# Attention output turned by VectorE and stored by DMA with its dimensions on rows, in place of TensorE transposes and a gather by head

## The chip, the cores and the metric

One core of a Trainium2 chip runs the whole program in one launch. The metric is the time of one execution in device microseconds: 1343.61 us is the median of three executions of the kernel before (1341.55 to 1344.13 us).

Names used below: TensorE (PE in the profile, its weight loads PEld), VectorE (DVE), ScalarE (ACT), GpSimd (POOL) and SyncE (SP), which issues all DMAs of this kernel. PSUM is the memory that TensorE writes; it has eight banks, called `ps[:, 0]` to `ps[:, 7]`.

## The reference

A block of two layers on x of shape (2, 2048, 256): `x = x + LN(attention(LN(x)))`, then `x = x + LN(ffn(LN(x)))`. What the change touches is the end of the attention:

```python
at = jax.nn.softmax(sc, axis=-1)                  # sc: (2, 16 heads, 2048, 2048)
out = jnp.einsum('bhqk,bhkc->bhqc', at, vv)       # 16 dimensions per head
out = jnp.transpose(out, (0, 2, 1, 3)).reshape(B, T, d)
return _project(_exp_map(mu, out @ Wo.T))
```

The feed-forward layer mixes each token with the one before it, and computes `sigmoid(xr @ Wr.T) * (relu(xk @ Wk.T)**2 @ Wv.T)`.

## The kernel before

Every engine has a program of its own, written out by hand in its final order; engines meet through semaphores, and an engine that waits holds up all that stands behind it in its program. There are 32 heads (16 for each of 2 batches). For one head all 2048 queries are taken at once, in 4 chunks of 512, and the keys go by in 16 key blocks (`kb`) of 128.

A head, on TensorE (`head`, L1288): for each key block `scores` (L1243) writes the scores of two halves of the queries to banks 0 to 3. ScalarE takes the exponential of each half (L555, one instruction of 128x1024 from PSUM; 32 for a head). `weigh` (L1254) multiplies the exponentials with the values of the head (16 dimensions, a column of ones for the denominator, zeros up to 32 columns). The four query chunks go to the four groups of 32 rows of bank 6 or 7: row `32*c + i` is dimension i of chunk c, row `32*c + 16` its denominator, and the columns are 512 queries. A head's last `weigh` stands in key block 0 of the next head. In key blocks 3 to 10 `group_scores` (L1195) makes, ahead of time, products from which VectorE finds the shift of the next head (`max_groups`, L804, a maximum over 128x1024 for each pair); `group_scores` of one pair waits until the maximum of the pair before is taken. `turn_max` and `shift_rows` finish the shift, and SP writes it into the queries by four small DMAs (`set_shift`, L251).

What happens to the sum of a head before the change: VectorE copies the bank to SBUF (`copy_out`, L906); TensorE transposes it in four 128x128 blocks back into the bank (`turn_out`, L1266), one each in key blocks 2, 12, 13 and 14 of the next head (`TURNS_AT`); VectorE then divides (`divide`, L910: a reciprocal, L914, and a multiply, L917) and writes tokens on rows, head by head, to `o_heads`. The projection with Wo needs the 256 dimensions on rows. So GpSimd first gathers 16 heads into tokens of 256 dimensions, chunk by chunk (`gather`, L363, four instructions a chunk), TensorE transposes them (`turn_attention`, L1273, eight blocks), VectorE (`turned`, L939) or ScalarE (`out_vT`, L563) copies them to SBUF, and `out_product` (L1279) multiplies, 16 matmuls a chunk.

The projection of the first batch (chunks 0 to 3) stands inside the last head: in its even key blocks up to 6 a `turn_attention`, in its odd ones up to 7 an `out_product`. VectorE takes its results (L952), their statistics, the map back to the sphere (`exp_map`, L868) and the clip (`clip_rows`, L896). The last head's `copy_out` and `divide` stand behind that in VectorE's program, then `out_norm` (L962, small dependent steps on 128x16), `attention_norm` (L1002, 16 instructions at L998), sums and statistics, and `to_tokens` for the feed-forward layer. Two of the sums go to GpSimd (`residual`, L389), behind its gathers. The second batch (chunks 4 to 7) is projected after the last head: TensorE has the products of chunks 4 to 6, then `turn_tokens(0)` for the feed-forward layer, then chunk 7. ScalarE takes the results (`out`, L568: copy out and row norms), two chunks before it answers the norm's square root (`token_norm(0)`), two after.

SP's queue in a head: `refill` (12 DMAs, the keys and queries of a later head), then `set_shift` of the next head.

Of the kernel before, what the change touches and what calls it, by code (L numbers as in the profile page):

```python
# [28 lines left out]
P = 128  # L29
# [34 lines left out]
TURNS_AT = (2, 12, 13, 14)  # L64
# [15 lines left out]
def sandwich(nc, x, wq, wk, wv, wo, wr, wkf, wvf, mus, ident, headsum, sign, diag, out):  # L80
    with ExitStack() as ctx:
# [3 lines left out]
        def sem(name):  # L85
# [25 lines left out]
        o_heads = y_sb[:, :, :].rearrange("p a b -> p (a b)").rearrange(by_head, g=HEADS, k=KB)  # L111
# [28 lines left out]
        oT = square[:, 0:2, :]  # L140
        rden = sb("rden", [P, 2, CB, QC])
# [33 lines left out]
        s_scores, s_exp, s_pv, s_oT, s_otr, s_rden, s_out = map(  # L175
            sem, ("s_scores", "s_exp", "s_pv", "s_oT", "s_otr", "s_rden", "s_out"))

        e_token, e_tr, e_trc, e_wo, e_woc, e_ss = map(sem, ("e_token", "e_tr", "e_trc", "e_wo", "e_woc", "e_ss"))
# [37 lines left out]
        def _(sp):  # L216
# [43 lines left out]

            def batch_stored(b):
# [49 lines left out]
        def _(pool):  # L311
# [50 lines left out]

            def gather(c, first=0, heads=H):  # L363

                b, cc = c // BC, c % BC
                for j in range(CB):
                    last = nc.gpsimd.tensor_tensor(
                        token[:, c % 2, j, first * DH:(first + heads) * DH].rearrange("p (h i) -> p h i", h=heads),
                        o_heads[:, b * H + first:b * H + first + heads, cc * CB + j, :],
                        one_col[:, :].unsqueeze(2).broadcast_to([P, heads, DH]), ALU.mult)  # L370
                return last


            pool.wait_ge(s_out, H)
            for c in range(BC):
                after(pool, e_tr, c - 1)
                gather(c).then_inc(e_token, 1)
            pool.wait_ge(s_out, HEADS - 1)
            for c in range(BC, BC + 2):
                pool.wait_ge(e_tr, c - 1)  # L380
                gather(c, 0, H - 1)
            pool.wait_ge(s_out, HEADS)
            for c in range(BC, BC + 2):
                gather(c, H - 1, 1).then_inc(e_token, 1)
            for c in range(BC + 2, CHUNKS):
                pool.wait_ge(e_tr, c - 1)
                gather(c).then_inc(e_token, 1)
# [1040 lines left out]
```

## Time and profile before

| | us |
|---|---|
| median of three executions | 1343.61 |
| the profiled execution | 1342.83 |
| its span, first to last instruction | 1341.0 |
| TensorE busy in the span | 1212.6 (90%) |
| ScalarE busy in the span | 1147.6 (86%) |
| VectorE busy in the span | 650.5 (49%) |
| GpSimd busy in the span | 124.7 (9%) |

Stages in the span: up to about 174 us norms, projections and the first shift; 174 to 1179 us the 32 heads, about 30.7 us each, the last one longer because the projection of the first batch stands in it; 1179 to about 1209 us the end of the attention; from there the feed-forward layer. All times below are in us from the start of the span, durations in us unless marked ns. The busy time of an engine says how long it worked, not whether the end waited for it: that is read from what stands in brackets behind an instruction, the idle time of its engine just before it and what ended it.

### The profile page before, as it was taken

To read this page: it belongs to the slowest core of one execution; us is meant where nothing else is said; L and a number is where in the kernel's file an instruction comes from. 1 tells how busy PE (TensorE), PEld (TensorE's weight loads), DVE (VectorE), ACT (ScalarE), POOL (GpSimd) and SP (SyncE) were. 2 spreads that over 40 slices of the span, in tenths; PEclk is the share of its full clock that TensorE was granted. 3 is DMA by queue.
4 is the path that set the end of the run, shared out by engine and by line. 5 is a ranking of instruction groups with operands and counts; after the bars stand their busy time and mean duration, and the time that the engine had idled before them with its cause. 6 is when DMAs were issued, how large, how long until landed. Compare 5 with 4: busy or idle time off the path is not lost.

```text
span 1341.0 us, 20323 instructions
## 1 busy us (share of the span) xinstructions
PE 1212.6 (90%) x7776; PEld 376.4 (28%) x7776; DVE 650.5 (49%) x1148; ACT 1147.6 (86%) x1390; POOL 124.7 (9%) x138
## 2 busy tenths in 40 slices
PE   0998989999999999999999999999999999878894
PEld 0543412222222222222222222222222223446563
DVE  6663433433444444334334444443343344598987
ACT  3564489999999999999999999999999998647572
POOL 2233310000000000000000000000000010130113
PEclk9998989999999999999999999999999999989998
DMA  5223210011000000000101000000101100000003
GB/s 182 53 72 100 65 33 25 24 34 30 30 26 24 24 24 24 24 24 24 34 30 30 27 24 24 24 24 24 25 24 34 31 7 1 1 0 1 1 16 110
DMA packets 33192, 44.90 MB, mean 33 GB/s; under 512 B 6727, under 2 KB 25031, under 8 KB 33095
## 3 DMA queue, kind: packets, MB, share of 16 engines
q1 hardware_dynamic: 33095, 43.61, 11.0%
q8 instruction: 61, 1.00, 0.3%
q14 instruction: 36, 0.29, 0.1%
HBM read 30.87 MB, written 12.58 MB: 32 GB/s over the span
## 4 chain that ended last, share of the span: by engine, by line
ACT 33%; issue 26%; PE 25%; DVE 13%; POOL 1%; SPq 1%; DMA 1%; ACTq 0%; DVEq 0%; POOLq 0%
ACT work L555 30%; PE ps L1262 9%; PE ps L1250 6%; PE ps L1151 3%; PE ps L1144 3%; DVE stats L671 3%; PE ps L1270 2%; DVE work L1037 1%; DVE v_sb L998 1%; DVE y_sb L998 1%; DVE y_sb L715 1%; DVE v_sb L900 1%; PE ps L1137 1%; DMA k_parts<-parts 1%; PE ps L1171 1%
## 5 line engine op out<-in xcount | busy, mean ns | idle before, releaser
L555 ACT ACTIVATE work<-ps 128x1024 f32<-128x1024 f32 x1024 | 969.6, 1022 | 32.3 <-PE ps L1250 23.9
L1262 PE MATMUL ps<-work,v_head 128*32 128x512 f32 x4096 | 547.6, 607 | 0.1
L807 DVE TENSOR_REDUCE group_max<-ps 128x2 f32<-128x1024 f32 x248 | 304.1, 1226 | 265.3 <-PE ps L1185 265.3
L1250 PE MATMUL ps<-q_two,k_two 64*128 64x512 f16 x1408 | 274.2, 389 | 29.8 <-ACT work L555 20.7
L1250 PEld LDWEIGHTS ps<-q_two,k_two 64*128 64x128 f16 x1408 | 67.3, 93 | 361.6 <-ACT work L555 316.5
L1250 PE MATMUL ps<-parts 64*128 64x512 f16 x640 | 124.6, 386 | 9.2 <-ACT work L555 6.5
L1262 PEld LDWEIGHTS ps<-work,v_head 128*32 128x32 f32 x4096 | 80.7, 108 | 123.8 <-issue 122.8
L335 POOL TENSOR_TENSOR v_head<-v_sb,one_col 128x256 f32<-128x256 f32 x32 | 19.5, 612 | 901.8 <-PE ps L1262 901.8
L914 DVE RECIPROCAL rden<-ps 128x16 f32<-128x16 f32 x32 | 8.2, 258 | 172.2 <-PE ps L1270 172.2
L1185 PE MATMUL ps<-group_sums,q_two 63*128 63x512 f16 x352 | 70.6, 379 | 7.2 <-DMA q_two<-q_parts 5.4
L1250 PEld LDWEIGHTS ps<-parts 64*128 64x128 f16 x640 | 30.9, 92 | 159.6 <-ACT work L555 140.9
L1137 PE MATMUL ps<-ident_sb,token 128*128 128x128 f32 x192 | 28.2, 295 | 49.3 <-DVE token L769 34.3
L464 ACT ACTIVATE square<-work 120x512 f32<-120x512 f32 x32 | 20.1, 627 | 49.6 <-DVE work L777 49.6
L908 DVE COPY square<-ps 128x512 f32<-128x512 f32 x32 | 22.1, 691 | 67.0 <-PE ps L1262 67.0
L341 POOL TENSOR_TENSOR parts<-work,parts 120x512 f16<-120x512 f32 x32 | 37.4, 1168 | 111.6 <-ACT parts L468 111.6
L1270 PEld LDWEIGHTS ps<-ident_sb,square 128*128 128x128 f32 x128 | 17.4, 139 | 103.6 <-issue 101.5
L1151 PE MATMUL ps<-work,w_kf 128*128 128x512 f32 x64 | 34.4, 688 | 10.1 <-DVE work L1037 10.1
L777 DVE TENSOR_SCALAR work<-ps 120x512 f32<-120x512 f32 x32 | 21.9, 689 | 43.7 <-PE ps L1151 43.7
L1270 PE MATMUL ps<-ident_sb,square 128*128 128x128 f32 x128 | 40.7, 326 | 1.2 <-DVE square L908 1.2
L815 DVE TENSOR_SCALAR shift_row<-ps 16x128 f16<-16x128 f32 x32 | 8.9, 279 | 67.6 <-PE ps L1207 67.6
L1137 PEld LDWEIGHTS ps<-ident_sb,token 128*128 128x128 f32 x192 | 23.5, 151 | 58.7 <-issue 39.6
L428 ACT ACTIVATE sc_sd<-sc_var,ln_eps 128x16 f32<-128x16 f32 (+2 forms) x9 | 2.7, 303 | 36.8 <-DVE sc_var L687 35.0
(148 smaller groups left out, 949.9 us busy)
## 6 DMA issues: line engine op xcount, KB each, us to landing
k_two<-k_parts SPq DMA_DIRECT2D x44, 128.0 KB
x_sb<-in_x SPq DMA_DIRECT2D x8, 512.0 KB, 8.3
out<-y_sb SPq DMA_DIRECT2D x8, 512.0 KB, 2.9
q_parts<-parts SPq DMA_DIRECT2D x16, 240.0 KB, 2.4
k_parts<-parts SPq DMA_DIRECT2D x16, 240.0 KB, 2.4
k_two<-k_parts SPq DMA_DIRECT2D x44, 64.0 KB
q_two<-q_parts SPq DMA_DIRECT2D x44, 64.0 KB
k_two<-k_parts SPq DMA_DIRECT2D x44, 60.0 KB
```

The lines of the kernel that those rows point to most:

```text
L341: nc.gpsimd.tensor_tensor(parts[0:SR, t, 1, :], clipped[0:SR, t, :], parts[0:SR, t, 0, :], ALU.subtract).then_inc(s_p1, 1)
L555: nc.scalar.activation(probs[:, (m * KB + kb) % RING, half * 2 * CT:(half + 1) * 2 * CT].rearrange("p (a q) -> p a q", a=2), ps[:, half * ...
L671: last = nc.vector.bn_stats(stats[:, c * CB + j, :], src[:, c * CB + j, first:D])
L807: nc.vector.tensor_reduce(group_max[:, m % 2, j:j + CB + 1:CB], ps[:, 4:6, :], AX_X, ALU.max).then_inc(s_gmax, 1)
L998: last = nc.vector.tensor_scalar(dst(j), src[:, blk, :], sc[shift][:, blk:blk + 1], sc[scale][:, blk:blk + 1], ALU.subtract, ALU.mult)
L1137: last = nc.tensor.transpose(ps[:, 4 + k, j * P:(j + 1) * P], token[:, par, j, k * P:(k + 1) * P], ident_sb[:, :])
L1144: last = nc.tensor.matmul(ps[:, bank, (j % 2) * D:(j % 2 + 1) * D], left[:, k, j * P:(j + 1) * P], w[:, k, :], start=(k == 0), stop=(k == ...
L1151: last = nc.tensor.matmul(ps[0:rows, bank, :], w[:, k, dt * rows:(dt + 1) * rows], right[:, k, :], start=(k == 0), stop=(k == KT - 1))
L1185: return nc.tensor.matmul(ps[:, bank, :], qT[m % 3][rows, q0:q0 + P], group_sums[rows, :], start=True, stop=True)
L1250: last = nc.tensor.matmul(ps[:, half * 2 + n, :], kT[m % 3][rows, kb * P:(kb + 1) * P], qT[m % 3][rows, half * CT:(half + 1) * CT], start= ...
L1262: last = nc.tensor.matmul(ps[c * VW:(c + 1) * VW, 6 + m % 2, :], v_head[:, m % 2, kb, :], probs[:, (m * KB + kb) % RING, c * CT:(c + 1) * ...
L1270: nc.tensor.transpose(ps[:, 6 + m % 2, j * P:(j + 1) * P], oT[:, m % 2, j * P:(j + 1) * P], ident_sb[:, :]).then_inc(s_otr, 1)
```

## The change

The head's sum stays with dimensions on rows. `divide` now takes the bank as soon as the last `weigh` of the head is done: VectorE transposes it in squares of 32x32 (`nc.vector.transpose`, 128x512, from PSUM to SBUF), which puts the queries of each square on rows; it takes the reciprocal of the 16 denominators of a row and multiplies, both in SBUF; and it transposes back (128x512, SBUF to SBUF) into one of two buffers. It waits for a semaphore after each of the four steps. SP then stores the head by four DMAs of 16 rows x 512 columns (32 KB) into `o_dims`, where the 256 dimensions of a chunk lie on 2 x 128 rows, as `out_product` reads them. Gone are `copy_out`, `turn_out`, `gather`, `turn_attention`, `turned` and `out_vT`. In VectorE's program `divide` stands where `copy_out` stood, ahead of the head's maxima; in SP's queue `store_out(g - 3)` stands between `refill(g)` and `set_shift(g - 1)`.

```diff
-        o_heads = y_sb[:, :, :].rearrange("p a b -> p (a b)").rearrange(by_head, g=HEADS, k=KB)
+        o_dims = y_sb[:, :, :].rearrange("p (c j) d -> p c (j d)", c=CHUNKS).rearrange("p c (k t) -> p c k t", k=KT)
...
-        oT = square[:, 0:2, :]
-        rden = sb("rden", [P, 2, CB, QC])
+        o_head = square[:, 0:2, :]
+        o_turned = square[:, 2, :]
+        o_tokens = o_turned.rearrange("p (j i) -> p j i", i=VW)
+        rden = sb("rden", [P, KB])
...  SP
+            def store_out(g):
+                sp.wait_ge(s_out, g + 1)
+                b, h = g // H, g % H
+                row = h % (P // DH) * DH
+                for c in range(QC):
+                    sp.dma_start(o_dims[row:row + DH, b * BC + c, h * DH // P, :],
+                                 o_head[c * VW:c * VW + DH, g % 2, :]).then_inc(s_dims[g % 2], 16)
...
             for g in range(3, HEADS):
                 refill(g, g // H, g % 3)
+                store_out(g - 3)
                 set_shift(g - 1, (g - 1) % 3)
+            store_out(HEADS - 3)
             set_shift(HEADS - 1, (HEADS - 1) % 3)
+            store_out(HEADS - 2)
+            store_out(HEADS - 1)
...  GpSimd: gather() and its eight calls are taken out
...  ScalarE
-            def out_vT(c):
-                act.wait_ge(e_tr, c + 1)
-                after(act, e_wo, 2 * (c - 1))
-                nc.scalar.activation(vT[:, c % 2, :, :], ps[:, 4:6, :], ACT.Copy).then_inc(e_trc, 1)
...  VectorE
-            def copy_out(g, m):
+            def divide(g, m):
                 dve.wait_ge(s_pv, g * KB + KB)
-                nc.vector.tensor_copy(oT[:, m % 2, :], ps[:, 6 + m % 2, :]).then_inc(s_oT, 1)
-            def divide(g, m):
-                dve.wait_ge(s_otr, (g + 1) * CB)
...
+                nc.vector.transpose(o_turned, ps[:, 6 + m % 2, :]).then_inc(s_turned, 1)
+                dve.wait_ge(s_turned, g + 1)
+                nc.vector.reciprocal(rden[:, :], o_tokens[:, :, DH:DH + 1].rearrange("p j o -> p (j o)")
                                      ).then_inc(s_rden, 1)
                 dve.wait_ge(s_rden, g + 1)
...
+                nc.vector.tensor_tensor(o_tokens[:, :, 0:DH], o_tokens[:, :, 0:DH],
+                                        rden[:, :].unsqueeze(2).broadcast_to([P, KB, DH]), ALU.mult
+                                        ).then_inc(s_divided, 1)
+                dve.wait_ge(s_divided, g + 1)
+                after(dve, s_dims[m % 2], 16 * QC * (g // 2))
+                nc.vector.transpose(o_head[:, m % 2, :], o_turned).then_inc(s_out, 1)
...  head(g) on VectorE
                 sum_groups(g + 1, m + 1, loaded)
                 if not first:
-                    copy_out(g - 1, m - 1)
+                    divide(g - 1, m - 1)
                 for pair in range(PAIRS):
                     max_groups(g + 1, m + 1, pair)
                 shift_rows(g + 1, m + 1, 4)
-                if not first:
-                    divide(g - 1, m - 1)
...  TensorE
-            def turn_out(g, m, some=range(CB)):
-            def turn_attention(c):
...
             def out_product(c, bank):
-                pe.wait_ge(e_trc, c + 1)
+                if c % BC == 0:
+                    for n in range(2):
+                        pe.wait_ge(s_dims[n], 16 * QC * (c // BC + 1) * H // 2)
                 for n in range(2):
                     after(pe, e_woc, (c - 1) * 2 + n + 1)
                     for j in range(2):
-                        last = by_token(bank + n, 2 * n + j, vT[:, c % 2], w_sb["o"])
+                        last = by_token(bank + n, 2 * n + j, o_dims[:, c], w_sb["o"])
...  head(g) on TensorE
-                    if kb in TURNS_AT and not first and not last:
-                        turn_out(g - 1, m - 1, (TURNS_AT.index(kb),))
...
-                    if last and kb < 2 * BC:
-                        if kb % 2 == 0:
-                            turn_attention(kb // 2)
-                        else:
-                            out_product(kb // 2, 4)
+                    if last and kb < 2 * BC and kb % 2 == 1:
+                        out_product(kb // 2, 4)
...  after the last head
-            pe.wait_ge(s_out, HEADS)
-            turn_attention(BC)
+            pe.wait_ge(s_turned, HEADS)
             for c in range(BC, CHUNKS):
-                pe.wait_ge(e_trc, c + 1)
-                if c + 1 < CHUNKS:
-                    turn_attention(c + 1)
-                else:
+                if c + 1 == CHUNKS:
                     turn_tokens(0)
                 out_product(c, 6)
```

## Rows read from the trace of the kernel before

**Rows 1.** Page, costliest groups: shapes, count | busy us, mean ns | idle before, releaser.

```profile
L555 ACT ACTIVATE work<-ps 128x1024 f32<-128x1024 f32 x1024 | 969.6, 1022 | 32.3 <-PE ps L1250 23.9
```

**Rows 2.** Timeline of head 30, key blocks 2 and 3: start, us, engine, line, operation [idle].

```profile
1103.47 0.33 PE L1270 MATMUL ps<-ident_sb,square 128*128 128x128 f32 x1
1103.73 0.39 PE L1250 MATMUL ps<-q_two,k_two 64*128 64x512 f16 x2
...
1104.16 1.02 ACT L555 ACTIVATE work<-ps 128x1024 f32<-128x1024 f32 x1 [0.19 <-PE ps L1250]
```

**Rows 3.** Timeline of VectorE in the same head.

```profile
1099.86 0.69 DVE L908 COPY square<-ps 128x512 f32<-128x512 f32 x1 [1.93 <-PE ps L1262]
...
1104.38 1.23 DVE L807 TENSOR_REDUCE group_max<-ps 128x2 f32<-128x1024 f32 x1 [3.83 <-PE ps L1185]
```

**Rows 4.** Timeline of the last head, TensorE's weight loads and ScalarE, around the projection.

```profile
1133.01 0.42 PEld L1270 LDWEIGHTS ps<-ident_sb,square 128*128 128x128 f32 x4 [0.84 <-issue]
...
1133.39 3.32 PEld L1144 LDWEIGHTS ps<-w_o,vT 128*128 128x128 f32 x16
...
1137.48 1.94 ACT L555 ACTIVATE work<-ps 128x1024 f32<-128x1024 f32 x2 [3.63 <-PE ps L1250]
...
1138.58 0.85 PEld L1137 LDWEIGHTS ps<-ident_sb,token 128*128 128x128 f32 x8 [0.84 <-issue]
...
1139.60 0.11 PEld L1250 LDWEIGHTS ps<-q_two,k_two 64*128 64x128 f16 x4 [0.17 <-ACT work L555]
...
1156.62 3.32 PEld L1144 LDWEIGHTS ps<-w_o,vT 128*128 128x128 f32 x16 [0.84 <-DVE vT L942]
```

**Rows 5.** Timeline of VectorE behind the last head.

```profile
1180.65 0.67 DVE L908 COPY square<-ps 128x512 f32<-128x512 f32 x1
...
1182.07 0.26 DVE L914 RECIPROCAL rden<-ps 128x16 f32<-128x16 f32 x1 [0.75 <-PE ps L1270]
1182.36 0.42 DVE L917 TENSOR_TENSOR y_sb<-ps,rden 128x256 f32<-128x256 f32 x1
1182.71 0.17 DVE L969 TENSOR_SCALAR sc_z<-stats 128x16 f32<-128x16 f32 x1
...
1187.85 10.60 DVE L998 TENSOR_SCALAR v_sb<-v_sb,sc_shift,sc_scale 128x256 f32<-128x256 f32 x16
```

**Rows 6.** Timeline of VectorE, the same steps for the second batch.

```profile
1244.11 0.17 DVE L969 TENSOR_SCALAR sc_z<-stats 128x16 f32<-128x16 f32 x1
...
1248.00 4.71 DVE L998 TENSOR_SCALAR v_sb<-v_sb,sc_shift,sc_scale 128x256 f32<-128x256 f32 x8
```

**Rows 7.** Timeline of GpSimd behind the last head: the gathers of chunks 6 and 7.

```profile
1184.94 2.34 POOL L367 TENSOR_TENSOR token<-y_sb,one_col 128x256 f32<-128x256 f32 x4 [0.42 <-PE ps L1137]
1188.19 2.47 POOL L367 TENSOR_TENSOR token<-y_sb,one_col 128x256 f32<-128x256 f32 x4 [0.91 <-PE ps L1137]
```

**Rows 8.** SP's queue, what it waited for: us in total, times, longest.

```profile
SPq L257 <- DVE shift_row L815: 566.5, 31, 28.2
```

**Rows 9.** Timeline behind the last head, TensorE and ScalarE.

```profile
1187.90 5.54 PE L1144 MATMUL ps<-w_o,vT 128*128 128x256 f32 x16
...
1207.14 0.31 ACT L428 ACTIVATE sc_sd<-sc_var,ln_eps 128x16 f32<-128x16 f32 x1 [7.01 <-DVE sc_var L687]
...
1209.30 1.94 PE L1137 MATMUL ps<-ident_sb,token 128*128 128x128 f32 x8 [7.21 <-DVE token L998]
```

**Rows 10.** Timeline ahead of the first head: four small DMAs, and the scores that wait.

```profile
169.23 2.53 SPq L257 DMA_DIRECT2D q_two<-shift_row  x4
...
172.84 0.61 PE L1250 MATMUL ps<-q_two,k_two 64*128 64x512 f16 x2 [0.41 <-DMA q_two<-shift_row]
```

**Rows 11.** Line 232, stores of 32 KB from SBUF: time from issue to landing.

```profile
DMA to landing us min/median/max: 1.6/1.7/6.2
```

**Rows 12.** Groups by line: a copy of 128x1024 from PSUM on VectorE.

```profile
L942 DVE COPY vT<-ps 128x1024 f32<-128x1024 f32 x4 | 4.8, 1211 | 0.3 <-PE ps L1137 0.3
```

**Rows 13.** Busy time by stretch (PE, PEld, DVE, ACT, POOL), granted clock, DMA.

```profile
1185.00:1186.00 1.00, 0.00 (x0) 0.00 (x0) 0.93 (x3) 0.92 (x1) 1.00 (x2) 0.50 0.00 0
```

More of the change, by code:

```diff
@@ L174, in sandwich @@
         s_shift = [sem(f"s_shift{n}") for n in range(2)]
-        s_scores, s_exp, s_pv, s_oT, s_otr, s_rden, s_out = map(
-            sem, ("s_scores", "s_exp", "s_pv", "s_oT", "s_otr", "s_rden", "s_out"))
-        e_token, e_tr, e_trc, e_wo, e_woc, e_ss = map(sem, ("e_token", "e_tr", "e_trc", "e_wo", "e_woc", "e_ss"))
+        s_scores, s_exp, s_pv, s_turned, s_rden, s_divided, s_out = map(
+            sem, ("s_scores", "s_exp", "s_pv", "s_turned", "s_rden", "s_divided", "s_out"))
+        s_dims = [sem(f"s_dims{n}") for n in range(2)]
+        e_wo, e_woc, e_ss = map(sem, ("e_wo", "e_woc", "e_ss"))
         e_bn0, e_clip, e_bn, e_norm, e_x1, e_bn1 = map(sem, ("e_bn0", "e_clip", "e_bn", "e_norm", "e_x1", "e_bn1"))
@@ L361, in _ @@
                 load_v(g, g % 2)
[L363 to L387, printed above, removed]
             def residual(c):
@@ L619, in _ @@
             answer("y0", "inn", ACT.Sqrt, 0, one_eps)
-            out_vT(BC)
             answer("sd", "var", ACT.Sqrt, 0, ln_eps)
@@ L957, in _ @@
             clip_rows(0, BC)
-            copy_out(HEADS - 1, 1)
             divide(HEADS - 1, 1)
@@ L1069, in _ @@
             to_tokens(0)
-            dve.wait_ge(e_tr, CHUNKS)
             to_tokens(1)
@@ L1258, in weigh @@
                     pe.wait_ge(s_vhead, g + 1)
-                    after(pe, s_out, g - 1)
+                    after(pe, s_turned, g - 1)
                 for c in range(QC):
@@ L1264, in weigh @@
                 last.then_inc(s_pv, 1)
-            def turn_out(g, m, some=range(CB)):
-                pe.wait_ge(s_oT, g + 1)
-                for j in some:
-                    nc.tensor.transpose(ps[:, 6 + m % 2, j * P:(j + 1) * P],
-                                        oT[:, m % 2, j * P:(j + 1) * P], ident_sb[:, :]).then_inc(s_otr, 1)
-            def turn_attention(c):
-                pe.wait_ge(e_token, c + 1)
-                after(pe, e_trc, c)
-                after(pe, e_woc, 2 * min(c, BC))
-                transposes(c % 2, e_tr)
             def out_product(c, bank):
-                pe.wait_ge(e_trc, c + 1)
+                if c % BC == 0:
+                    for n in range(2):
+                        pe.wait_ge(s_dims[n], 16 * QC * (c // BC + 1) * H // 2)
                 for n in range(2):
@@ L1326, in _ @@
             weigh(HEADS - 1, HEADS - 1, KB - 1)
-            turn_out(HEADS - 1, HEADS - 1)
             def turn_tokens(c):
```

20 lines of the change are left out of this document (removed).

## The prediction, made before the change was run

> **What bounds the kernel now.** I read the busy times by stretch first, then the idle time ahead of ScalarE's exponentials, then the timeline of one head, of the last head and of the stretch behind it.
>
> From 174 to 1179 us the exponentials set the pace: 1024 of them fill 969.6 us, with 32.3 us of idle time between them, of which TensorE's scores end 23.9 [rows 1]. Whatever the change takes from TensorE or VectorE in a head can give back only that idle time. It lies in two places. In each of heads 1 to 30 there is one gap, at key block 3: 0.19 us in 24 of them, 0.20 in five, 0.15 in one; the row shown is one [rows 2]. That is 30 x 0.19 = 5.7 us. Nearly all the rest is in the last head, where the four products of the first batch keep TensorE from the scores: ScalarE sits idle 3.6 us behind the first product [rows 4].
>
> Behind the last head VectorE is the bound. From the copy at 1180.65 it goes on with hardly a pause through `out_norm`, the 16 normalisations from 1187.85 and the sums; ScalarE waits 7.01 us for its variance and TensorE 7.21 us for its tokens [rows 5, 9]. So a product of the second batch may come some us later there and cost nothing, while a microsecond of VectorE counts.
>
> **Part 1: `turn_out` leaves the heads.** The gap at key block 3 has its cause in the rows: one transposed block starts at 1103.47, and the scores behind it start 0.26 us later, at 1103.73; the exponential starts 0.43 us after that, 0.19 late [rows 2]. Without the block the scores start at 1103.47 and the exponential could start at 1103.90; its engine comes free at 1104.16 - 0.19 = 1103.97. The gap closes with 0.07 us to spare. The three other blocks of a head have no gap behind them and give nothing. Gain 5.7 us; between 0 (another limit at the same place) and 5.7.
>
> **Part 2: `divide` moves ahead of the maxima.** No row shows a VectorE transpose. Per 128x512 I bound it by 0.42 us (a multiply with half the elements) [rows 5] and 1.21 us (a copy of twice the elements) [rows 12], and take 0.69, the copy of the very shape from the same bank [rows 3], for both transposes. With the reciprocal's 0.26, the multiply's 0.42 and three hand-overs of 0.03 (1182.07 + 0.26 to 1182.36) [rows 5] a `divide` is 2 x 0.69 + 0.77 = 2.15 us, between 1.6 and 3.2. The Trainium skill (Vector Engine (DVE) Microarchitecture Reference, section 3.8) has the 32x32 array sustain one element per cycle and lane; an estimate from that at VectorE's 0.96 GHz is 0.53 us before any fixed cost, and no run here shows it yet. By it alone the `divide` would be 1.8 us and the forecast the same within 0.3 us.
>
> In a head it starts where the copy did, at 1099.86, and what is queued behind it on VectorE, the first maximum, has its input at 1104.38; VectorE was idle 3.83 us ahead of that [rows 3]. Without the transposed block the input comes 0.26 earlier, so 4.26 us are there, and even 3.2 fits. Cost 0, covered by that idle time.
>
> **Part 3: four DMAs a head on SP.** They wait for the `divide`, about 2.2 us after the head's last sum, early in the next head. Ahead of them stands `refill`, already issued; behind them `set_shift`, for whose row SP now waits 566.5 / 31 = 18.3 us on average [rows 8]. Four small DMAs take SP 2.53 us to issue [rows 10]. Both fit in the 18.3 us, so cost 0. The buffers go round by two, so a `divide` waits for stores issued a whole head before: 0.
>
> **Part 4: the last head.** `turn_attention` takes 1.02 us of TensorE each time (1138.58 to 1139.60), and the four blocks of `turn_out` 0.38 (1133.01 to 1133.39) [rows 4]. Not all of it comes back, since scores must wait for the exponentials whose bank they reuse. Ahead of the first product stand both, 1.40 us; ScalarE's queue then holds the scores back, and by the spacing of the exponentials (1.94 us for two) [rows 4] I get the product 1.0 us earlier. In each later round the first scores start at 1138.58, but the second must wait for the exponentials that run from 1137.48 to 1139.42 [rows 4]; they start at 1139.50, the sum with the values 0.32 later instead of 0.54 behind 1139.60, and the product is 0.33 us earlier. The products lie (1156.62 - 1133.39) / 3 = 7.74 us apart [rows 4], so 7.41 then. 1.0 + 3 x 0.33 = 2.0 us; bounds 0 and 4 x 1.02 + 0.38 = 4.5. VectorE's `exp_map` and `clip_rows` hang on the fourth product and come earlier by the same. The projection's new wait for the stores of heads 0 to 15 is long fulfilled.
>
> **Part 5: behind the last head.** VectorE's `divide` there was 1182.71 - 1180.65 = 2.06 us with the wait for TensorE [rows 5] and is 2.15: a loss of 0.1 (bounds: a gain of 0.5, a loss of 1.1). `out_norm` took 1187.85 - 1182.71 = 5.14 us for the first batch [rows 5] and 1248.00 - 1244.11 = 3.89 for the second [rows 6], same steps; the difference of 1.25 stands beside the gather of chunk 6, 2.34 us on GpSimd [rows 7]. The 16 normalisations took 10.60 us [rows 5]; eight of the second batch beside one `residual` 4.71 [rows 6], so 16 beside two would be 9.42, and the 1.18 left over stand beside the gather of chunk 7, 2.47 us [rows 7]. Without gathers both come back: 2.4 us. The Trainium skill (SBUF — State Buffer, Who interferes with whom) calls this an exclusive lock: a VectorE instruction that needs the shared port waits out the whole GpSimd one. By that both gathers would be lost in full and give back 2.34 + 2.47 = 4.8 us; the rows give half, as some steps run between.
>
> The product of chunk 4 now waits for DMAs. `s_out` comes at 1180.65 + 2.15 = 1182.80; the nearest rows, four DMAs that TensorE waits for, took 172.84 - 169.23 = 3.6 us from the first issue until the scores ran [rows 10], and a 32 KB store lands in 1.7 us (the slowest 6.2) [rows 11]. So the product starts about 1186.5 instead of 1187.90 [rows 9], and at worst, 2.5 + 6.2 us, at 1191.5. It saves 1.4 or loses 3.6 us, and neither counts: the 7.0 and 7.2 us that ScalarE and TensorE wait for VectorE [rows 9], less the 2.3 by which VectorE is early, still cover 4.7. The eight-block transposes of four chunks and the copies to `vT` fall away under the same cover. TensorE's granted clock costs nothing new: it was already at its lower level, 0.50 (1.2 GHz), in the us from 1185, though transposes had run just ahead [rows 13], and the product of chunk 4 took 5.54 us [rows 9]; I keep that.
>
> **Sum.** 5.7 + 2.0 + 2.4 - 0.1 = 10.0 us. The profiled execution took 1342.83 us (span 1341.0), so 1332.8; the median of the runs, 1343.61, lies 0.8 above it, so **1333.6 us**.
>
> **The rivals.**
> (a) The gap stays, because the first pair of group products in key block 3, and not the block ahead of it, makes TensorE late; only 0.07 us of margin speak against it. Then 4.3 us are left: 1339.3.
> (b) The end gains nothing: the stores land so late (over 4.7 us beyond the old start) that TensorE's order, chunk 6 ahead of the first tokens, is the bound. 1333.6 + 2.4 = 1336.0.
> (c) Both: 1341.7, no difference that can be told.
> (d) GpSimd's gathers cost VectorE their whole length, as the lock has it: 2.4 us more gain, 1331.2.
> (e) Slower: VectorE's transpose of 4-byte elements goes at a fraction of a copy's rate. It decides from 2T + 0.77 = 4.26, T = 1.75 us: beyond that the first maximum is late, TensorE waits in `group_scores` with the scores queued behind it, and ScalarE stands. At T = 2.4 (twice the dearest row) a `divide` is 5.6 us, 1.3 late in each of 30 heads; TensorE's own slack of some 0.4 us a key block leaves 0.9, or 27 us, and 3.4 more behind the last head: 1364. For it: no row shows the operation. Against it: every VectorE row here, from PSUM or SBUF, goes by its elements at about one pass.
>
> **How the numbers follow.** Chances: forecast 0.58, (a) 0.12, (b) 0.08, (c) 0.08, (d) 0.04, (e) 0.10. About 0.2% (2.7 us) is what a measurement of this kernel can tell from no change, so below 1340.9 is faster: 0.58 + 0.12 + 0.08 + 0.04 = 0.82; within it 0.08; slower 0.10. The range runs from 1331.0 (the case d, or half of the larger bound of part 4) to 1339.5 (a): it leaves out (c) and (e), 0.18.
>
> **What would show it.** In the profile after: no 0.19 gap in heads 1 to 30, each head shorter by it; transposes near 0.69 us, and idle time of about 2 us still ahead of the first maximum; products of the last head 7.4 us apart; VectorE's small steps of `out_norm` at 3.9 us in all and its 16 normalisations at 9.4. The forecast is wrong if a gap of ScalarE remains in each head, if the transposes take over 1.2 us, or if TensorE reaches the first tokens later than VectorE has them.

## The result, and the profile after

The changed kernel takes 1322.97 us (median of four runs, 1321.74 to 1323.46) against 1343.09 us for the kernel before, measured beside it: a ratio of 0.985, 95% interval 0.9836 to 0.9863. The forecast was 1333.6 us with a range from 1331.0 to 1339.5. The direction was right; the gain is twice the one forecast and lies outside the range.

The profiled execution has a span of 1320.0 us, against 1341.0. The stretches below are taken from the starts of single instructions in the two traces, in us.

| stretch | before | after | difference | forecast |
|---|---|---|---|---|
| first instruction to first exponential | 173.83 | 172.93 | -0.90 | 0 |
| head 0 | 32.34 | 32.34 | 0.00 | 0 |
| heads 1 to 30 | 921.89 | 907.19 | **-14.70** | **-5.7** |
| last head, 1st to 18th exponential (the four products) | 32.65 | 30.66 | -1.99 | -2.0 |
| last head, 18th to last exponential | 17.28 | 17.40 | +0.12 | 0 |
| last exponential to `divide` | 2.66 | 2.53 | -0.13 | 0 |
| `divide` to the first tokens | 27.12 | 24.60 | -2.52 | -2.3 |
| first tokens to the end | 133.25 | 132.29 | -0.96 | 0 |

So one term of the sum failed, that of the heads. The first and the last stretch hold no edit of the change. Their lengths wander between executions: in the profiles of this study from 172.9 to 175.0 and from 132.2 to 133.9 us, and I make nothing of their -0.90 and -0.96.

The page of after, the costliest group on ScalarE: shapes, count | busy us, mean ns | idle before it, releaser.

```profile
L544 ACT ACTIVATE work<-ps 128x1024 f32<-128x1024 f32 x1024 | 960.5, 1023 | 24.8 <-PE ps L1215 22.3
```

Against [rows 1] the idle time ahead of the exponentials fell by 7.5 us, from 32.3 to 24.8, and the "busy" time fell by 9.1, from 969.6 to 960.5. The same 1024 instructions, 1.02 us each in both kernels, are busy for less time, and for that the forecast had no place. What it means shows best in the timeline of ScalarE, where instructions share a row as long as the gaps between them are short (the shortest gap that begins a new row here is 0.15 us): start, us, operation, count [idle before the first]. Before, from the middle of the heads (these rows did not stand among the numbered ones):

```profile
612.54 30.54 ACT L555 ACTIVATE work<-ps 128x1024 f32<-128x1024 f32 x32 [0.20 <-PE ps L1250]
643.26 30.54 ACT L555 ACTIVATE work<-ps 128x1024 f32<-128x1024 f32 x32 [0.19 <-PE ps L1250]
```

After, the same view:

```profile
622.13 30.06 ACT L544 ACTIVATE work<-ps 128x1024 f32<-128x1024 f32 x32 [0.18 <-PE ps L1215]
652.37 30.06 ACT L544 ACTIVATE work<-ps 128x1024 f32<-128x1024 f32 x32 [0.18 <-PE ps L1215]
```

Each row holds the 32 exponentials of a head, yet those of after are 0.48 us shorter, and the gap in brackets is nearly the same: 0.20 at key block 3 before, 0.18 at key block 12 after. From row to row a head is 643.26 - 612.54 = 30.72 us before and 652.37 - 622.13 = 30.24 after. The explanation stands in rows that the forecast had: two exponentials of 1.02 us took 1.94 us together [rows 2, 4], so a fed ScalarE starts one every 0.92 us, ahead of the end of the one before. And in [rows 1] 1024 x 1.022 = 1046.5 us of instructions fit into 969.6 us. An exponential can come up to 0.1 us late without any idle time beside it. At 0.92 us a head would be 29.44 us; before it was 1.28 late, and the row shows 0.20 of that.

The rows also leave out short gaps that the engine did have. The groups by line add up every gap; before, the 960 exponentials of heads 1 to 30 (window 207 to 1128 us): shapes, count | busy us, mean ns | idle before, releaser of the gaps of 0.15 us and more.

```profile
L555 ACT ACTIVATE work<-ps 128x1024 f32<-128x1024 f32 x960 | 908.7, 1022 | 13.3 <-PE ps L1250 5.7
```

After (window 206 to 1112.4 us):

```profile
L544 ACT ACTIVATE work<-ps 128x1024 f32<-128x1024 f32 x960 | 900.0, 1023 | 7.2 <-PE ps L1215 5.4
```

So before, a head had 13.3 / 30 = 0.44 us of idle time and not 0.20. Instruction by instruction there is 0.15 us a head behind the three late blocks, in gaps of 0.02 to 0.10, and 0.10 behind the transpose of the maxima. Of the 14.7 us that these heads gained, 6.1 were idle time and some 8.6 were not.

The rest of the profile came out near the forecast. VectorE in a head (timeline):

```profile
631.15 0.72 DVE L890 STREAM_TRANSPOSE square<-ps 128x512 f32<-128x512 f32 x1 [7.94 <-PE ps L1227]
...
632.65 0.71 DVE L900 STREAM_TRANSPOSE square<-square 128x512 f32<-128x512 f32 x1
635.50 1.23 DVE L788 TENSOR_REDUCE group_max<-ps 128x2 f32<-128x1024 f32 x1 [2.14 <-PE ps L1150]
```

The transposes take 0.72 and 0.71 us, a `divide` 2.2 with its hand-overs, and 2.14 us of VectorE's idle time are left ahead of the first maximum, where [rows 3] had 3.83.

ScalarE in the last head, around the second and third product (timeline):

```profile
1128.34 3.77 ACT L544 ACTIVATE work<-ps 128x1024 f32<-128x1024 f32 x4 [3.62 <-PE ps L1215]
1135.73 3.77 ACT L544 ACTIVATE work<-ps 128x1024 f32<-128x1024 f32 x4 [3.62 <-PE ps L1215]
```

VectorE behind the last head:

```profile
1163.05 0.70 DVE L890 STREAM_TRANSPOSE square<-ps 128x512 f32<-128x512 f32 x1
...
1165.17 0.13 DVE L935 TENSOR_SCALAR sc_z<-stats 128x16 f32<-128x16 f32 x1
...
1169.01 9.32 DVE L964 TENSOR_SCALAR v_sb<-v_sb,sc_shift,sc_scale 128x256 f32<-128x256 f32 x16
```

TensorE in the same stretch:

```profile
1169.28 12.78 PE L1109 MATMUL ps<-w_o,y_sb 128*128 128x256 f32 x48 [6.61 <-DMA y_sb<-square]
1189.10 1.97 PE L1102 MATMUL ps<-ident_sb,token 128*128 128x128 f32 x8 [7.04 <-DVE token L964]
```

The products of the last head are 7.39 us apart (forecast 7.41; 7.74 by [rows 4]). `divide` takes 2.12 us, `out_norm` 1169.01 - 1165.17 = 3.84 (5.14 by [rows 5]) and the normalisations 9.32 (10.60 by [rows 5]). TensorE waits 6.61 us for the DMAs, and even so another 7.04 us for its tokens.

### The profile page after: what moved, and what is told of

It reads as the page before. It is cut to its first block, busy times and chain, and to the rows that moved or that the text cites. A ratio compares the mean times of both kernels' runs of the same rounds, so it can differ in the third digit from the quotient of the medians.

```text
span 1320.0 us, 20058 instructions
## 1 busy us (share of the span) xinstructions
PE 1169.5 (89%) x7584; PEld 349.5 (26%) x7584; DVE 666.5 (50%) x1176; ACT 1134.5 (86%) x1386; POOL 104.8 (8%) x98
## 4 chain that ended last, share of the span: by engine, by line
ACT 38%; issue 29%; PE 17%; DVE 13%; POOL 1%; SPq 1%; DMA 1%; ACTq 0%; DVEq 0%; POOLq 0%
ACT work L544 35%; PE ps L1227 5%; PE ps L1215 4%; PE ps L1109 3%; PE ps L1116 3%; DVE stats L652 3%; DVE work L1003 1%; DVE v_sb L964 1%; DVE y_sb L964 1%; DVE y_sb L696 1%; DVE v_sb L881 1%; DMA k_parts<-parts 1%; PE ps L1136 1%; POOL k_two L337 1%; PE ps L1172 0%
## 5 line engine op out<-in xcount | busy, mean ns | idle before, releaser
L544 ACT ACTIVATE work<-ps 128x1024 f32<-128x1024 f32 x1024 | 960.5, 1023 | 24.8 <-PE ps L1215 22.3
L890 DVE STREAM_TRANSPOSE square<-ps 128x512 f32<-128x512 f32 x32 | 22.9, 717 | 247.3 <-PE ps L1227 247.3
L1102 PE MATMUL ps<-ident_sb,token 128*128 128x128 f32 x128 | 18.8, 294 | 45.8 <-DVE token L750 34.3
L1109 PE MATMUL ps<-w_o,y_sb 128*128 128x256 f32 x128 | 32.9, 418 | 6.6 <-DMA y_sb<-square 6.6
L1116 PE MATMUL ps<-vT,w_q 128*120 128x512 f32 x64 | 31.9, 638 | 1.2 <-ACT vT L482 1.2
L1116 PE MATMUL ps<-vT,w_k 128*120 128x512 f32 x64 | 32.4, 631 | 0.0
L1109 PE MATMUL ps<-w_v,vT 128*128 128x256 f32 x128 | 30.8, 383 | 0.0
```

Of the source, the lines that this page charges most:

```text
L544: nc.scalar.activation(probs[:, (m * KB + kb) % RING, half * 2 * CT:(half + 1) * 2 * CT].rearrange("p (a q) -> p a q", a=2), ps[:, half * ...
L890: nc.vector.transpose(o_turned, ps[:, 6 + m % 2, :]).then_inc(s_turned, 1)
L1109: last = nc.tensor.matmul(ps[:, bank, (j % 2) * D:(j % 2 + 1) * D], left[:, k, j * P:(j + 1) * P], w[:, k, :], start=(k == 0), stop=(k == ...
L1116: last = nc.tensor.matmul(ps[0:rows, bank, :], w[:, k, dt * rows:(dt + 1) * rows], right[:, k, :], start=(k == 0), stop=(k == KT - 1))
```

## The experiments

**Theory.** In the heads TensorE's order sets the pace: it goes from one pair of scores to the next through `weigh`, and whatever it does behind `weigh` delays the scores, and so the exponentials, whether or not a gap shows. Ahead of `weigh`, between the two score pairs of a key block, it waits for ScalarE anyway, so that a little work there is free. By that the change gained its 14.7 us by taking four blocks out of a bad place. In the profile of after the transpose of the maxima (L1172) still stands behind `weigh`, with the scores 0.21 us later; a key block on, TensorE sits 0.41 us between the two score pairs until ScalarE has read the bank (timeline):

```profile
651.73 0.28 PE L1172 MATMUL ps<-ident_sb,group_max 128*16 128x128 f32 x1
651.94 0.70 PE L1215 MATMUL ps<-q_two,k_two 64*128 64x512 f16 x4
...
653.56 0.39 PE L1215 MATMUL ps<-q_two,k_two 64*128 64x512 f16 x2
654.36 0.39 PE L1215 MATMUL ps<-q_two,k_two 64*128 64x512 f16 x2 [0.41 <-ACT work L544]
```

**Rival.** The heads gained by VectorE's part: no copy, and the division out of the way of the maxima.

The time of a head by key blocks, from the starts of the exponentials (mean of heads 1 to 29, us); the experiments below are in it:

| kernel | blocks 0-5 | 6-11 | 12-15 | head |
|---|---|---|---|---|
| before | 11.49 | 11.23 | 8.01 | 30.73 |
| after | 11.32 | 11.23 | 7.69 | 30.24 |
| `late` | 11.27 | 11.23 | 8.00 | 30.51 |
| `first` | 11.58 | 11.23 | 7.62 | 30.43 |
| `before_slot` | 11.32 | 11.23 | 7.75 | 30.31 |
| `max_slot` | 11.32 | 11.23 | 7.48 | 30.03 |
| `twice` | 11.32 | 11.23 | 7.69 | 30.25 |

**late.** The three late blocks back into the changed kernel, as transposes that nobody reads; no other engine has any more to do.

```diff
+                    if kb in (12, 13, 14) and not first and not last:
+                        nc.tensor.transpose(ps[:, 5, 0:P], ident_sb[:, :], ident_sb[:, :])
                     if kb == G_FIRST + PAIRS and not last:
                         turn_max(g + 1, m + 1, 4)
```

> The changed kernel with one 128x128 transpose of the identity put back on TensorE behind the weighing at key blocks 12, 13 and 14 of heads 1 to 30, into a bank that nobody reads; VectorE and the queues do what they do in the changed kernel. Theory (the three late blocks of a head cost the loop of scores and exponentials 0.31 us a head although no idle time stood beside them): 30 heads longer by 9.4 us in all, 1332.3 us, and the spacing of the exponential's starts at blocks 12 to 14 as before the change (about 1.12, 1.04 and 1.12 us where the changed kernel has 1.20, 0.91 and 1.01). Rival (VectorE's part of the change gave the heads their time: no copy ahead of the maxima, the division out of PSUM's way): no change, 1323.0 us. The recorded forecast's own step (late blocks have no gap and cost nothing) also gives 1323.0.

Measured: 1332.05 us, 9.1 more than after. In its profile heads 1 to 30 are 8.1 us longer. Key blocks 12 to 15 take 8.00 us, 0.31 more than after, as expected, and nearly the 8.01 of the kernel before; 0.05 came back in key blocks 0 to 5. TensorE there (timeline):

```profile
627.18 0.33 PE L1260 MATMUL ps<-ident_sb 128*128 128x128 f32 x1
627.45 0.39 PE L1215 MATMUL ps<-parts 64*128 64x512 f16 x2
```

ScalarE in the same head:

```profile
625.99 3.82 ACT L544 ACTIVATE work<-ps 128x1024 f32<-128x1024 f32 x4 [0.18 <-PE ps L1215]
629.99 26.33 ACT L544 ACTIVATE work<-ps 128x1024 f32<-128x1024 f32 x28 [0.18 <-PE ps L1215]
```

A block puts the scores behind it off by 0.27 us. Of the three blocks only one makes a second gap of 0.18; the rest of the loss is inside rows that show none. The blocks with "no gap behind them" cost over half of what the heads gained, and VectorE had no part in it.

**first.** The same for the block at key block 2, whose gap the forecast saw: the diff is that of `late` with `(2,)`.

> The changed kernel with one 128x128 transpose of the identity put back on TensorE behind the weighing at key block 2 of heads 1 to 30. Theory (a block behind the weighing costs the loop its own time, 0.17 us a head at this place): 5.1 us longer, 1328.1 us, with a gap of about 0.2 us on ScalarE a head as in rows 2. Rival (the gap at block 2 was VectorE's: its copy held the first group maxima): no change, 1323.0 us.

Measured: 1329.17 us, 6.2 more; heads 1 to 30 are 5.7 longer, 0.15 us of gap each.

```profile
608.17 30.27 ACT L544 ACTIVATE work<-ps 128x1024 f32<-128x1024 f32 x32 [0.15 <-PE ps L1215]
```

The block costs 11.58 - 11.32 = 0.26 us where the group products follow at once, the 0.26 us by which it puts the scores off in [rows 2]; 0.07 came back behind key block 11. `late` and `first` together make 8.1 + 5.7 = 13.8 of the 14.7 us.

**before_slot.** The kernel before with nothing changed but the place of the four blocks.

```diff
                         group_scores(g + 1, m + 1, kb - G_FIRST)
+                    if kb in TURNS_AT and not first and not last:
+                        turn_out(g - 1, m - 1, (TURNS_AT.index(kb),))
                     if kb + 1 < KB:
...
-                    if kb in TURNS_AT and not first and not last:
-                        turn_out(g - 1, m - 1, (TURNS_AT.index(kb),))
```

> The kernel before with its four blocks of a head's output at the same four key blocks, but ahead of the weighing: between the two score products, where TensorE waits 0.4 us for ScalarE in the blocks without group products. VectorE's copy, its division behind the maxima, the gathers and the last head stay as before. Theory (what a block costs depends on where it stands in TensorE's order): most of the 14.4 us that the 30 heads gained comes without the rest of the change, 1329 to 1331 us against 1343.1. Rival (the heads gained by VectorE's part, or by TensorE having less to do at all): 1343 us.

Measured: 1330.87 us, ratio 0.9908 (0.9895 to 0.9922). Its heads 1 to 30 are 12.7 us shorter than before, with the copy, the division behind the maxima and all four blocks still there. The rival falls as an account of these 12.7 us. The other 2.0 of the 14.7, 0.07 us a head, stay open: the four blocks may not be wholly free in their new place, or VectorE's part may count for that much. TensorE (timeline):

```profile
655.23 0.39 PE L1250 MATMUL ps<-q_two,k_two 64*128 64x512 f16 x2
655.55 0.33 PE L1270 MATMUL ps<-ident_sb,square 128*128 128x128 f32 x1
655.81 0.39 PE L1250 MATMUL ps<-q_two,k_two 64*128 64x512 f16 x2
```

From one pair of scores to the next are 0.58 us with a block between them.

**max_slot.** The changed kernel with the last transpose of a head moved the same way.

```diff
                         group_scores(g + 1, m + 1, kb - G_FIRST)
+                    if kb == G_FIRST + PAIRS and not last:
+                        turn_max(g + 1, m + 1, 4)
...
-                    if kb == G_FIRST + PAIRS and not last:
-                        turn_max(g + 1, m + 1, 4)
```

> The changed kernel with the one transpose that is left in a head, that of the group maxima at key block 11, moved from behind the weighing to between the two score products of the same block. Theory: the spacing of 1.20 us behind it falls to about 1.0, the 0.18 us gap of ScalarE a head goes, 5 to 6 us over 30 heads, 1317 to 1318 us. Rival (TensorE waits there for the last group maximum, and holds the scores up instead; or the gap at block 12 belongs to the end of the group products): no change or some us slower.

Measured: 1317.28 us, 5.7 less than after. No gap of ScalarE begins a new row over two heads (timeline, cut to 60 us):

```profile
639.35 61.08 ACT L544 ACTIVATE work<-ps 128x1024 f32<-128x1024 f32 x65
```

TensorE's scores are 0.60 us apart there, with the transpose between them. With nothing between them they are 0.52 and 0.59 apart in turn in this kernel (651.06 to 651.65, of which TensorE waits 0.20 for ScalarE), so a transpose just about fills that room:

```profile
647.31 0.39 PE L1215 MATMUL ps<-q_two,k_two 64*128 64x512 f16 x2
647.63 0.28 PE L1172 MATMUL ps<-ident_sb,group_max 128*16 128x128 f32 x1
647.91 0.39 PE L1215 MATMUL ps<-q_two,k_two 64*128 64x512 f16 x2
```

Heads 1 to 30 are 6.3 us shorter; 0.9 was lost in the last head, for another reason (the last section).

**twice.** Both transposes of a `divide` made twice.

```diff
+                link(nc.vector.transpose(o_turned, ps[:, 6 + m % 2, :]))
                 nc.vector.transpose(o_turned, ps[:, 6 + m % 2, :]).then_inc(s_turned, 1)
...
+                link(nc.vector.transpose(o_head[:, m % 2, :], o_turned))
                 nc.vector.transpose(o_head[:, m % 2, :], o_turned).then_inc(s_out, 1)
```

> The changed kernel with each of the two 128x512 transposes of a head's division made twice on VectorE (0.72 and 0.71 us in the profile after, 1.45 us more a head). Theory (VectorE's part lies in its own idle time in the heads, 2.14 us ahead of the first group maximum, and counts once, behind the last head): heads 1 to 30 as they were, 1.5 us more behind the last head, 1324.4 us. Rival (the division on VectorE's path sets the heads, or its reads of PSUM hold TensorE or ScalarE up): up to 30 times 1.45 us, 1366 us.

Measured: 1325.74 us, 2.8 more than after. In the profile the heads take 30.25 us (0.2 in all), and behind the last head the stretch from the last exponential to the normalisations is 1.47 us longer, as expected; the rest of the difference of the medians is of the size by which the stretches without an edit wander. VectorE in a head:

```profile
632.63 0.72 DVE L890 STREAM_TRANSPOSE square<-ps 128x512 f32<-128x512 f32 x1 [7.94 <-PE ps L1229]
...
636.98 1.23 DVE L788 TENSOR_REDUCE group_max<-ps 128x2 f32<-128x1024 f32 x1 [0.65 <-PE ps L1152]
```

The idle time ahead of the first maximum falls from 2.14 to 0.65 and nothing else moves: part 2 of the forecast, cost 0 under that cover, is shown with its size.

**gather.** GpSimd works behind the last head again.

```diff
+            pool.wait_ge(s_out, HEADS)
+            for n in range(16):
+                wide = 1 if n < 8 else H
...
+                nc.gpsimd.tensor_tensor(into.rearrange("p (h i) -> p h i", h=wide),
+                                        x_sb[:, 24 + n % 8, 0:wide * DH].rearrange("p (h i) -> p h i", h=wide),
+                                        one_col[:, :].unsqueeze(2).broadcast_to([P, wide, DH]), ALU.mult)
```

> The changed kernel with sixteen multiplications put back on GpSimd behind the last division, eight of 128x16 and eight of 128x256, SBUF to SBUF as the gathers of the kernel before had them (their results are not read). Theory (they slowed VectorE's normalisations beside them, and their going gave 2.5 us between the division and the first tokens): 2.4 us between the division and the first tokens, 1325.4 us. By the whole GpSimd time of the gathers beside VectorE, as with a lock that lets only one of the two run: 4.8 us, 1327.8. Rival (the 2.5 us came from the order of TensorE's and ScalarE's work there): no change, 1323.0.

Measured: 1326.34 us, 3.4 more; between `divide` and the first tokens 2.0 us, 1.47 in `out_norm` and 0.55 in the normalisations. GpSimd (timeline):

```profile
1167.41 1.62 POOL L383 TENSOR_TENSOR work<-x_sb,one_col 128x16 f32<-128x16 f32 x8 [79.91 <-DVE square L909]
1168.99 4.69 POOL L383 TENSOR_TENSOR vT<-x_sb,one_col 128x256 f32<-128x256 f32 x8
```

VectorE beside it:

```profile
1170.26 0.54 DVE L962 TENSOR_TENSOR sc_var<-sc_m,sc_a 128x16 f32<-128x16 f32 x1
1170.83 0.54 DVE L963 TENSOR_SCALAR sc_var<-sc_var 128x16 f32<-128x16 f32 x1
...
1172.56 9.87 DVE L973 TENSOR_SCALAR v_sb<-v_sb,sc_shift,sc_scale 128x256 f32<-128x256 f32 x16
```

These two steps of 128x16 take 0.17 us each in after and 0.54 here, beside GpSimd's work of 128x256; the steps beside its work of 128x16 hardly grew (0.16 to 0.22). VectorE loses 2.0 us in all to 1.62 + 4.69 = 6.3 us of GpSimd's work, and 4.8 is out.

**last.** TensorE's transposes of the last head again, without VectorE's copies of them.

```diff
+                    if last and kb < 2 * BC and (kb % 2 == 0 or kb == 1):
+                        after(pe, e_woc, 2 * (kb // 2))
+                        for n in range(4 if kb == 1 else 8):
+                            nc.tensor.transpose(ps[:, 4 + n // 4, n % 4 * P:(n % 4 + 1) * P], ident_sb[:, :], ident_sb[:, :])
```

> The changed kernel with TensorE's transposes of the last head put back as transposes of the identity: four behind the weighing of key block 1, eight at each of the key blocks 0, 2, 4 and 6, into the banks of the first batch's products. VectorE's copies of them are left out. Theory (TensorE's transposes alone held up the exponentials of the last head): 1.9 us between the first and the last exponential of that head, 48.1 to 50.0, 1324.9 us. Rival (what went there was the wait for VectorE's copies between transposes and product): 0 to 0.5 us.

Measured: 1326.14 us, 3.2 more. From the first to the 18th exponential of that head it takes 32.64 us, where after has 30.66 and before 32.65: 1.98 us, so the wait for the copies was no part of it. ScalarE has the pattern of before again, 7.74 us from product to product (1123.93 to 1131.67):

```profile
1123.93 1.94 ACT L544 ACTIVATE work<-ps 128x1024 f32<-128x1024 f32 x2 [3.63 <-PE ps L1215]
...
1131.67 1.94 ACT L544 ACTIVATE work<-ps 128x1024 f32<-128x1024 f32 x2 [3.25 <-PE ps L1215]
```

Another 0.9 us came behind the 18th exponential (the last section).

**late_store.** Eight DMAs to DRAM ahead of the last head's four.

```diff
+            sp.wait_ge(s_out, HEADS)
+            for n in range(8):
+                sp.dma_start(junk[n, :, :], o_head[n % QC * VW:n % QC * VW + DH, 1, :]).then_inc(s_junk, 16)
             store_out(HEADS - 1)
```

> The changed kernel with eight more DMAs of 16x512 elements, read from the last head's result, on SP's queue ahead of the four that put the last head's rows where the projection reads them; 0.6 us of issue each, 4.8 us in all. Theory (TensorE waits 7.4 us behind the second batch's products before the first tokens come, so the transfers have that much cover): 0 to 0.5 us, 1323.0 to 1323.5 us. Rival (b) of the forecast (the transfers lie on the path to the end): 4.8 us, 1327.8 us.

Measured: 1323.38 us, 0.4 more. TensorE's wait for the DMAs grows from 6.61 to 10.30 us, its wait for the tokens falls from 7.04 to 3.34, and the stretch from `divide` to the first tokens is unchanged. Part 5's cover is there, and rival (b) falls.

```profile
1174.74 12.84 PE L1115 MATMUL ps<-w_o,y_sb 128*128 128x256 f32 x48 [10.30 <-DMA y_sb<-square]
1190.91 1.10 PE L1108 MATMUL ps<-ident_sb,token 128*128 128x128 f32 x8 [3.34 <-DVE token L970]
```

**after_again.** The changed kernel once more.

> The changed kernel once more, unaltered, beside the next run: 1321.7 to 1323.5 us as in its first runs, if the stretches ahead of the heads and behind the first tokens (which differ by up to 2.1 and 1.6 us between the profiles of kernels with the same code there) average out.

Measured: 1324.17 us (1322.93 to 1324.65), ratio 0.9859 (0.9843 to 0.9876). Its median is 0.7 us above the range expected; its heads are the same to 0.01 us, and the stretch ahead of them is 2.1 us longer in this profile. Differences between medians of about 1 us say nothing here; the experiments above are read from the stretch that their edit touches.

**slots.** Can the last head's products stand in the free place too, in key blocks 12 to 15 of heads 18 to 25?

```diff
+                    if OUT_HEAD <= g < OUT_HEAD + 2 * BC and kb >= OUT_AT:
+                        out_piece(g - OUT_HEAD, kb - OUT_AT)
...
-                    if last and kb < 2 * BC and kb % 2 == 1:
-                        out_product(kb // 2, 4)
```

> The changed kernel with the transpose of the maxima between the score products, as in max_slot, and with the first batch's output products taken out of the last head: 64 products of 128x256, one each between the two score products of key blocks 12 to 15 of heads 18 to 25, into the bank that the group maxima have left; VectorE takes them out in the next head ahead of its division (0.7 us of its 2.1 us of idle time). The last head keeps VectorE's statistics, and asks ScalarE for its root at key block 6 in place of 10. Theory (a product of about 0.23 us between the score products costs nearly nothing; behind the weighing in the last head 16 of them cost 3.7 us a chunk): the last head falls from 49.0 us in max_slot by 13 to 15 us, heads 18 to 25 grow by at most 0.3 us each, 1302 to 1306 us. Rival (that idle time of TensorE is needed by the loop, so that a product costs its length there too): 64 times 0.23, about 15 us more in the heads, 1315 to 1320 us.

Measured: 1314.16 us (1314.14 to 1314.79), ratio 0.9788 (0.9773 to 0.9802): the fastest kernel of the study, 8 us above the theory's range and 0.8 below the rival's. The last head falls by 15.5 us against `max_slot`, to 33.5 (the edit also asks for that head's root at key block 6); the heads grow by 11.9. The place is not free for a product. TensorE (timeline):

```profile
739.73 0.39 PE L1219 MATMUL ps<-q_two,k_two 64*128 64x512 f16 x2
740.05 0.70 PE L1253 MATMUL ps<-w_o,y_sb 128*128 128x256 f32 x2
740.68 0.39 PE L1219 MATMUL ps<-q_two,k_two 64*128 64x512 f16 x2
```

The scores are now 0.95 us apart, 0.36 more than the 0.59 (mean of 0.58 and 0.60) around a transpose, and a head with four products takes 31.53 us against 30.03: 0.37 for each. What exceeds the room is paid, to within 0.02 us.

**slots_half.** Products of half the width in the same place.

```diff
+                ins = nc.tensor.matmul(ps[:, 5, at:at + P], left[:, k, j * P:(j + 1) * P],
+                                       w_sb["o"][:, k, h * P:(h + 1) * P], start=(k == 0), stop=(k == KT - 1))
```

> As slots, with the first batch's output products cut in two: 128x128 in place of 128x256, one (about 0.23 us) between the two score products of each of the key blocks 12 to 15 of heads 17 to 30, and the last two of the sixteen token blocks behind the weighing in the last head. The expectation of slots counted the two rows that the profile has for a product as two products: there are 32 of 128x256 at 0.46 us, four a head in slots, and there heads 18 to 25 grew by 1.5 us each, 11.9 in all. Theory (the place between the score products has room for some 0.3 us a key block, and only what exceeds it lengthens the loop): heads 17 to 30 grow by 0 to 0.3 us each, the last head by 1.9 us against slots, so 6 to 10 us less than slots, 1304 to 1308 us. Rival (the loop pays for TensorE time at any place, 0.37 of the 0.46 us): 14 heads of four products at 0.19 us, 10.6 us, and 1.9 us in the last head, 1314 to 1315 us.

Measured: 1315.56 us, near the rival's number. Half a product is not half as long:

```profile
1047.24 0.39 PE L1225 MATMUL ps<-q_two,k_two 64*128 64x512 f16 x2
1047.56 0.49 PE L1261 MATMUL ps<-w_o,y_sb 128*128 128x128 f32 x2
1047.98 0.39 PE L1225 MATMUL ps<-q_two,k_two 64*128 64x512 f16 x2
```

It takes 0.42 us until the scores start, not 0.23. The scores are 0.74 us apart, 0.15 over the room; the heads grow by 0.66 us, 0.165 for each. So the theory's rule holds: of a product of 0.63 us 0.37 are paid, of one of 0.42 us 0.165, all but some 0.25 us of either. By the rival's rule, a fixed share of the length, the shorter one would have paid 0.37 x 0.42 / 0.63 = 0.25; that its total came near is luck. The size that I gave the work was wrong, as was that of the last head: it grew by 4.7 us, not 1.9, of which 2.0 are a longer wait of ScalarE for the root at key block 6, since VectorE's statistics now stand behind the last of these products.

## Why the prediction was wrong, step by step

**What bounds the kernel now.** This is the step that failed: "Whatever the change takes from TensorE or VectorE in a head can give back only that idle time." It failed twice. First, the idle time was misread: "In each of heads 1 to 30 there is one gap" counts only the gaps that begin a row of the timeline, 5.7 us, and "Nearly all the rest is in the last head" was not added up. Of the 32.3 us 13.3 were in heads 1 to 30, and 17.3 in the last head. Second, even the true idle time is no upper bound. The exponentials start 0.92 us apart when fed and last 1.02, so the first 0.1 us of each delay is hidden in "busy"; of the 14.7 us gained some 8.6 came from there. The right ceiling was the time of a head less 32 x 0.92, 1.28 us and not 0.19, and each block had to be asked what it does to the start of the scores behind it.

**Part 1** is therefore the term that was mis-sized: 5.7 forecast, 14.7 measured. For the block at key block 2 the price was right, `first` gives 5.7 us, but in part by luck: the block costs 0.26 us a head where it stands, and 0.07 of that comes back at another place that the forecast did not look at. "The three other blocks of a head have no gap behind them and give nothing" was wrong: they had 0.15 us a head of short gaps, and by `late` they cost 0.31 us where they stand and 8.1 us over 30 heads. The forecast gave this part an upper bound of 5.7, so the range, too, was cut off at the wrong place. Rivals (a) and (c) supposed less and fell with it. One of the forecast's own signs of being wrong came true: a gap of 0.18 us remains in each head, now at key block 12 behind the transpose of the maxima. That the heads still gained so much shows again that the gap is not the measure.

**Part 2** was right: 0.72 and 0.71 us for a transpose (taken 0.69), 2.14 us of cover left (forecast about 2), nothing lost in the heads, not even with 1.45 us more (`twice`). The estimate of 0.53 us from the Trainium skill (Vector Engine (DVE) Microarchitecture Reference, section 3.8) lies about 0.2 us below the traces; with one size measured, no run here shows what part of a transpose goes by its elements. Rival (e), which needed 1.75 us, is out.

**Part 3** was right: SP still waits for the shift rows, 15.3 us on average (475.6 / 31 in the queue's own waits, 18.3 by [rows 8]), so the four DMAs of a head have cover.

**Part 4** was right: 2.0 us forecast, 1.99 measured, and `last` puts it on TensorE's transposes alone. **Part 5** was right as a sum, -2.52 against -2.3: `divide` 2.12 us (2.15), `out_norm` 3.84 (3.9), normalisations 9.32 (9.4). The DMAs took 4.0 us from the end of `divide` (1165.24) to the product (3.6) and are covered. `gather` gives back 2.0 of the 1.30 + 1.28 us that `out_norm` and the normalisations gained, so 0.6 are not shown to be GpSimd's. Rival (d), which let the exclusive lock of the Trainium skill (SBUF — State Buffer, Who interferes with whom) hold for every step of VectorE, asked for 4.8; the page has it only for VectorE instructions that use the ports shared with GpSimd. Single steps did wait, 0.54 us in place of 0.17, but most of GpSimd's time cost VectorE nothing, in after against before and in `gather`.

The spans differ by 21.0 us where the sum had 10.0. Of the 11.0 between them 9.0 are part 1, and 1.9 lie in the two stretches without an edit.

## What to carry to other kernels

A timeline that joins instructions into rows leaves out short gaps: take an engine's idle time from a sum over its instructions, and check that the parts add up to the whole. And where one engine's instructions overlap, even the full idle time understates what it loses: divide the stretch by the count of instructions, compare with the spacing of two of them that were fed, and take the difference as the most that can be gained. Ask of every block on the engine that feeds it not whether a gap stands behind it but how far it puts off the next input; a place where that engine waits anyway can be free or nearly so, up to a room that one row shows (here 0.59 us from scores to scores), and what exceeds it is paid. Moving four blocks within TensorE's order gave 12.7 of the 14.7 us that the heads gained by removing them.

## What the runs showed of the hardware

**Overlap on ScalarE.** Exponentials of 128x1024 last 1.02 us each and start as little as 0.90 us apart (the smallest spacing in all traces here; 0.92 is usual), without an idle time in the profile.

**Half the width of a product is not half its time.** Between scores, a product of 128x256 in f32 took 0.63 us from its start to the scores behind it (740.05 to 740.68), one of 128x128 0.42 (1047.56 to 1047.98), and a transpose of 128x128 0.26 (655.55 to 655.81).

**The granted clock in the last head.** Behind the root and its two table loads, 1.28 us each, during which TensorE had nothing to do, the granted clock fell to 0.50 (1.2 GHz). In `last` it stayed there longer than in after. Stretches of 2 us: length, TensorE busy (instructions), granted clock, DMA share, GB/s; after, from 1147 us:

```profile
1147.00:1149.00 2.00, 0.00 (x0) 1.00 0.00 0
...
1151.00:1153.00 2.00, 2.00 (x12) 0.50 0.00 0
1153.00:1155.00 2.00, 1.70 (x12) 0.95 0.00 0
```

`last`, from 1154 us:

```profile
1154.00:1156.00 2.00, 1.98 (x10) 0.50 0.00 0
1156.00:1158.00 2.00, 2.00 (x12) 0.50 0.00 0
1158.00:1160.00 2.00, 2.00 (x16) 0.60 0.00 0
```

With that go the 0.9 us that `last`, `max_slot` and `before_slot` have more between the 18th and the last exponential (18.3 us against 17.3 to 17.4 in the others with the root at key block 10): in these three, and in none of the others, the lower clock lasted about twice as long. What decides which of the two a kernel gets stays open.
